# Five instead of six of the eight key tiles of the probabilities turned by the matrix engine in fp32

**Profile.** One profiled execution on the slowest core, in us unless ns is written; L12 is line 12 of the kernel. 1 busy time (PEld: TensorE's weight loads), 2 busy tenths in 40 slices (PEclk: granted clock), 3 DMA queues, 4 the chain that ended last, 5 costly groups with the idle time before them and its releaser, 6 DMA issues.

```text
span 1341.8 us, 34033 instructions
## 1 busy us (share of the span) xinstructions
PE 1247.8 (93%) x11846; PEld 856.3 (64%) x11846; DVE 1154.9 (86%) x2700; ACT 1136.5 (85%) x2227; POOL 899.4 (67%) x1337
## 2 busy tenths in 40 slices
PE   3689998999999999999999999899999999899898
PEld 2456755677656775577755776567765777557555
DVE  6599999888898989889898888988899898887884
ACT  5499888988898888988889888898889888898792
POOL 6656667766687666866677766876668666684562
PEclk8799999999999999999999999999999999999999
DMA  8586647566675665668666675676656667842332
GB/s 260 150 178 141 158 116 146 127 145 159 123 150 132 152 145 133 131 134 162 142 131 134 131 163 127 141 127 154 150 128 141 142 147 149 166 96 68 95 68 56
DMA packets 467082, 184.54 MB, mean 138 GB/s; under 512 B 361568, under 2 KB 456160, under 8 KB 466912
## 3 DMA queue, kind: packets, MB, share of 16 engines
q1 hardware_dynamic: 466336, 181.31, 61.3%
q10 hardware_dynamic: 576, 1.05, 0.4%
HBM read 64.82 MB, written 33.55 MB: 73 GB/s over the span
## 4 chain that ended last, share of the span: by engine, by line
PE 61%; issue 10%; ACT 10%; DVE 8%; POOL 6%; DMA 3%; SPq 1%; DVEq 0%; ACTq 0%; POOLq 0%
PE t_ps L780 16%; PE s_ps L769 11%; PE o_ps L802 9%; PE side_ps L955 7%; PE side_ps L858 4%; ACT probs L1023 3%; PE o_ps L808 3%; PE side_ps L917 3%; PE side_ps L889 2%; ACT probs_t L1031 2%; POOL probs L1425 2%; DVE probs L1248 2%; ACT h L1049 2%; DVE probs L1230 1%; PE o_ps L817 1%
## 5 line engine op out<-in xcount | busy, mean ns | idle before, releaser
L1230 DVE CUSTOM_DVE_ANT_0 probs<-s_ps,mask_add 128x1024 f32<-128x1024 f32 x504 | 615.2, 1221 | 126.4 <-PE s_ps L769 121.1
L1023 ACT ACTIVATE probs<-probs,neg_max 128x1024 f32<-128x1024 f32 x504 | 583.1, 1157 | 94.6 <-DVE neg_max L1230 93.3
L1425 POOL TENSOR_TENSOR probs<-probs 128x256 f16<-128x256 f32 x504 | 349.0, 693 | 336.9 <-DVE probs L1248 336.2
L780 PEld LDWEIGHTS t_ps<-ident,probs 128*128 128x128 f32 x3024 | 352.4, 141 | 176.5 <-issue 77.6
L780 PE MATMUL t_ps<-ident,probs 128*128 128x128 f32 x3024 | 425.0, 275 | 41.1 <-ACT probs_t L1031 33.8
L1031 ACT COPY probs_t<-t_ps 128x512 f32<-128x512 f32 x512 | 298.0, 582 | 47.7 <-PE t_ps L780 41.7
L769 PE MATMUL s_ps<-k_op,q_op 128*128 128x512 f16 x1024 | 308.1, 383 | 12.7 <-DMA k_op<-qk_next 9.2
L1239 DVE COPY probs_t<-t_ps 128x256 f32<-128x256 f32 x512 | 211.2, 413 | 2.4 <-PE t_ps L780 2.0
L802 PE MATMUL o_ps<-probs_t,v_op 128*32 128x256 f32 x3072 | 205.1, 385 | 4.3 <-DVE o L1261 4.1
L1248 DVE CAST probs<-probs 128x256 f16<-128x256 f32 x504 | 186.3, 370 | 1.6 <-ACT probs L1023 1.3
L769 PEld LDWEIGHTS s_ps<-k_op,q_op 128*128 128x128 f16 x1024 | 86.8, 98 | 100.7 <-DVE neg_max L1230 44.1
(11 more groups left out here) (106 smaller groups left out, 1405.0 us busy)
## 6 DMA issues: line engine op xcount, KB each, us to landing
x_in<-in_x SPq DMA_DIRECT2D x62, 256.0 KB, 3.0
probs_t<-probs SPq DMA_TRANSPOSE x512, 2.5
qk_other<-qk SPq DMA_DIRECT2D x32, 256.0 KB, 2.5
out<-base SPq DMA_DIRECT2D x32, 256.0 KB, 2.4
v_next<-m SPq DMA_DIRECT2D x24, 256.0 KB, 2.4
v_op<-v_next SPq DMA_DIRECT2D x16, 384.0 KB, 3.7
qk_next<-qk SPq DMA_DIRECT2D x24, 256.0 KB, 2.6
q_op<-qk_next SPq DMA_DIRECT2D x20, 256.0 KB, 3.6
```

The costliest lines, as they stand in the source:

```text
L780: mm = pe.transpose(t_ps[:, half, P * j:P * j + P], probs_of(u)[:, P * k:P * k + P], ident32[:, :])
L1023: nc.scalar.activation(at, at, ACT.Exp, bias=neg_max[:, u:u + 1], scale=-1.0, accum_out=row_sum[:, u:u + 1]).then_inc(r.sems["exp"], 1)
L1230: nc.vector.tensor_tensor_reduce(out=probs_of(u), in0=s_ps[:, u % 2, :], in1=mask_add[:, 2 * qb + qt, :], scale=-1.0, scalar=3e38, op0=ALU ...
L1425: nc.gpsimd.tensor_tensor(probs16[:, u % 4, 1, :], probs_of(u)[:, KT * P:N], probs16[:, u % 4, 0, :], ALU.subtract).then_inc(r.sems["plo"], 1)
```

**Timings so far.**

| quantity | value |
|---|---|
| time, median of three | 1348.33 us |
| the profiled execution: time, span | 1343.61 us, 1341.8 us |
| busy over the span: PE, DVE, ACT, POOL | 93%, 86%, 85%, 67% |
| busy from 550 to 700 us: PE, DVE, ACT, POOL | 144.88, 133.11, 133.39, 102.96 us of 150 |
| granted TensorE clock from 100 to 1150 us | 1.00 |
| share of the DMA engines from 550 to 700 us | 0.68 |
| DMA turn of the probabilities (128 x 512 fp16): issue on SP, landing | 1.19, 2.5 us |
| DMA turn of h (128 x 1024 fp16): issue on SP, landing | 1.23, 3.3 us |
| cast on DVE at 600.87 us, 256 columns, and at 607.40 us, 512 columns | 0.28, 0.43 us |

**Computes.**

```python
h = relu(layernorm(x))
q, k, v = (split_heads(h @ W.T + b) for W, b in ((Wq, bq), (Wk, bk), (Wv, bv)))
scores = einsum('bhqd,bhkd->bhqk', q, k) / sqrt(32)
attn = softmax(where(adj == 0, -inf, scores))
x = x + einsum('bhqk,bhkd->bhqd', attn, v) @ Wo.T + bo
h = relu(layernorm(x))
mi, mj = h @ Wi.T, h @ Wj.T
x = x + deg * (mi + b) + adj @ mj
```

**Change tried.**

`KT`, the number of key tiles turned by PE in fp32, goes from 6 to 5; three tiles go by fp16 parts and DMA. There are three buffers of parts instead of four, each with its semaphore, counted on across graphs. v's fifth tile is kept in fp32, its sixth in fp16 parts of its own, through a part of `o16`. Small buffers (row maxima, row sums, statistics) become rings.

```diff
-KT = 6
+KT = 5
+V_KEPT = 16, 32, 64, 96
...
+    def turned(self, u):
+        u += UNITS * self.batch
+        return self.sems[f"pt{u % 3}"], 16 * (u // 3 + 1)
...
-        probs16 = sb("probs16", [P, 4, 2, (NT - KT) * P], F16)
+        probs16 = sb("probs16", [P, 3, 2, (NT - KT) * P], F16)
-        neg_max = sb("neg_max", [P, UNITS], F32)
-        row_sum = sb("row_sum", [P, UNITS], F32)
+        neg_max = sb("neg_max", [P, 8], F32)
+        row_sum = sb("row_sum", [P, 16], F32)
-        stats = sb("stats", [P, 16, 6], F32)
+        stats = sb("stats", [P, 4, 6], F32)
+        v16_third = o16[:, :, 1, N - D:N]
...
             def keep_v(r, n):
...
-                else:
+                if 2 * n + 1 == KT:
                     sp.wait_ge(*r.count("vlo", 1))
-                    sp.dma_start(v16_rows, v16).then_inc(r.sems["vkept"], 16)
+                    sp.dma_start(v16_rows[:, :, 0, :], v16_third).then_inc(r.sems["vkept"], 16)
+                elif 2 * n > KT:
+                    sp.wait_ge(*r.count("vlo", 2))
+                    for part in range(2):
+                        sp.dma_start(v16_rows[:, part, 1:, :], v16[:, part, :, :]).then_inc(r.sems["vkept"], 16)
...
             def times_v(r, k, tiles):
...
-                    for i in range(4):
-                        pe.wait_ge(*r.count(f"pt{i}", 16 * (2 * k + 2)))
+                    for u in range(8 * k + 5, 8 * k + 8):
+                        pe.wait_ge(*r.turned(u))
...
             def copy_v(r, n):
...
-                if 2 * n >= KT:
+                if 2 * n + 1 == KT:
+                    nc.scalar.activation(v16_third[:, 0, :], bank[:, D:2 * D], ACT.Copy,
+                                         scale=1.0 / W_SCALE).then_inc(r.sems["vhi"], 1)
+                elif 2 * n > KT:
...
             def probs_hi(r, u):
-                turned = f"pt{u % 4}"
                 dve.wait_ge(*r.count("exp", u + 1))
-                if r.known(turned, u // 4):
-                    dve.wait_ge(*r.count(turned, 16 * (u // 4)))
-                nc.vector.tensor_copy(probs16[:, u % 4, 0, :], probs_of(u)[:, KT * P:N]).then_inc(r.sems["phi"], 1)
+                if UNITS * r.batch + u >= 3:
+                    dve.wait_ge(*r.turned(u - 3))
+                nc.vector.tensor_copy(probs16[:, (UNITS * r.batch + u) % 3, 0, :], probs_of(u)[:, KT * P:N]).then_inc(r.sems["phi"], 1)
...
             def probs_lo(r, u):
                 pool.wait_ge(*r.count("phi", u + 1))
-                nc.gpsimd.tensor_tensor(probs16[:, u % 4, 1, :], probs_of(u)[:, KT * P:N], probs16[:, u % 4, 0, :],
+                halves = probs16[:, (UNITS * r.batch + u) % 3, :, :]
+                nc.gpsimd.tensor_tensor(halves[:, 1, :], probs_of(u)[:, KT * P:N], halves[:, 0, :],
                                         ALU.subtract).then_inc(r.sems["plo"], 1)
```

More of the change, by code:

```diff
@@ L234, in totals @@
             out |= {n: UNITS for n in ("scores", "masked", "exp", "copy0", "copy1", "phi", "plo")}
-            out |= {n: 16 * UNITS // 4 for n in ("pt0", "pt1", "pt2", "pt3")}
             out |= {n: BLOCKS for n in ("pv", "invunit", "inv", "invtp", "invt", "o32", "ohi", "olo")}
@@ L239, in totals @@
             out |= {n: len(self.projections) for n in ("qk32", "qkhi", "qklo")}
-            out |= {"v32": 4, "vhi": 1, "vlo": 1, "vkept": 64,
+            out |= {"v32": 4, "vhi": 2, "vlo": 2, "vkept": V_KEPT[-1],
                     "qkept": 64 + 16 * self.second, "kkept": 64 + 16 * self.second,
@@ L253, in __init__ @@
         self.before = earlier.plan if earlier else None
+        self.batch = earlier.batch + 1 if earlier else -1
         self.next = None
@@ L425, in gnn_kernel @@
             "phi", "plo",
-            "pt0", "pt1", "pt2", "pt3",
+            "pt0", "pt1", "pt2",
             "vhop0", "vhop1",
@@ L621, in keep_v @@
                 if n:
-                    sp.wait_ge(*r.count("vkept", 16 * n))
+                    sp.wait_ge(*r.count("vkept", V_KEPT[n - 1]))
                 if 2 * n < KT:
                     sp.wait_ge(*r.count("v32", n + 1))
-                    sp.dma_start(v_rows[:, 2 * n:2 * n + 2, :],
-                                 copied(r.plan, "v", n).rearrange("p (t c) -> p t c", t=2)).then_inc(r.sems["vkept"], 16)
-                else:
-                    sp.wait_ge(*r.count("vlo", 1))
-                    sp.dma_start(v16_rows, v16).then_inc(r.sems["vkept"], 16)
+                    tiles = min(2, KT - 2 * n)
+                    sp.dma_start(v_rows[:, 2 * n:2 * n + tiles, :],
+                                 copied(r.plan, "v", n)[:, 0:D * tiles].rearrange("p (t c) -> p t c", t=tiles)
+                                 ).then_inc(r.sems["vkept"], 16)
+                if 2 * n + 1 == KT:
+                    sp.wait_ge(*r.count("vlo", 1))
+                    sp.dma_start(v16_rows[:, :, 0, :], v16_third).then_inc(r.sems["vkept"], 16)
[3 more added lines that the diff above has]
+                        sp.dma_start(v16_rows[:, part, 1:, :], v16[:, part, :, :]).then_inc(r.sems["vkept"], 16)
             def load_qk(batch, g, done, which, rows, nodes=slice(0, N)):
@@ L650, in turn_probs @@
                     probs_t16[:, k % 2, hh, :, :, P * qt:P * qt + P].rearrange("p a t q -> p (a t) q"),
-                    probs16[:, u % 4, :, :].rearrange("p a n -> p (a n)")
-                ).then_inc(r.sems[f"pt{u % 4}"], 16)
+                    probs16[:, (UNITS * r.batch + u) % 3, :, :].rearrange("p a n -> p (a n)")
+                ).then_inc(r.turned(u)[0], 16)
             def store(r, i, b):
@@ L1022, in exponentials @@
                 at = probs_of(u)
-                nc.scalar.activation(at, at, ACT.Exp, bias=neg_max[:, u:u + 1], scale=-1.0,
-                                     accum_out=row_sum[:, u:u + 1]).then_inc(r.sems["exp"], 1)
+                nc.scalar.activation(at, at, ACT.Exp, bias=neg_max[:, u % 8:u % 8 + 1], scale=-1.0,
+                                     accum_out=row_sum[:, u % 16:u % 16 + 1]).then_inc(r.sems["exp"], 1)
             def copy_half(r, u):
@@ L1104, in copy_buffer_free @@
                     if 2 * i < KT:
-                        act.wait_ge(*r.count("vkept", 16 * (i + 1) - (0 if use >= 2 else 64)))
+                        act.wait_ge(*r.count("vkept", V_KEPT[i] - (0 if use >= 2 else V_KEPT[-1])))
                     else:
-                        act.wait_ge(*r.count("vlo", 1 - (0 if use >= 2 else 1)))
+                        act.wait_ge(*r.count("vlo", 2 - (0 if use >= 2 else 2)))
                 else:
@@ L1231, in mask_scores @@
                     out=probs_of(u), in0=s_ps[:, u % 2, :], in1=mask_add[:, 2 * qb + qt, :], scale=-1.0,
-                    scalar=3e38, op0=ALU.add, op1=ALU.min, accum_out=neg_max[:, u:u + 1]).then_inc(r.sems["masked"], 1)
+                    scalar=3e38, op0=ALU.add, op1=ALU.min, accum_out=neg_max[:, u % 8:u % 8 + 1]).then_inc(r.sems["masked"], 1)
             def copy_half(r, u):
@@ L1253, in inverse_sums @@
                     dve.wait_ge(*r.count("inv", k))
-                at = 8 * (k % BLOCKS)
+                at = 8 * (k % 2)
                 nc.vector.reciprocal(inv_unit[:, :], row_sum[:, at:at + 8]).then_inc(r.sems["invunit"], 1)
@@ L1272, in statistics @@
                     i = 2 * order + t
-                    nc.vector.bn_stats(stats[:, i, :], source[:, t, :]).then_inc(r.sems["stats"], 1)
+                    nc.vector.bn_stats(stats[:, i % 4, :], source[:, t, :]).then_inc(r.sems["stats"], 1)
                 for t in range(2):
@@ L1276, in statistics @@
                     dve.wait_ge(*r.count("stats", i + 1))
-                    nc.vector.bn_aggr(mean_var[:, i, :], stats[:, i, :]).then_inc(r.sems["moments"], 1)
+                    nc.vector.bn_aggr(mean_var[:, i, :], stats[:, i % 4, :]).then_inc(r.sems["moments"], 1)
             def h_hi(r, order):
@@ L1408, in v_lo @@
                 pool.wait_ge(*r.count("v32", n + 1))
-                pool.wait_ge(*r.count("vhi", 1))
-                nc.gpsimd.tensor_tensor(v16[:, 1, :, :], copied(r.plan, "v", n).rearrange("p (t c) -> p t c", t=2),
-                                        v16[:, 0, :, :], ALU.subtract).then_inc(r.sems["vlo"], 1)
+                pool.wait_ge(*r.count("vhi", n - 1))
+                if 2 * n + 1 == KT:
+                    nc.gpsimd.tensor_tensor(v16_third[:, 1, :], copied(r.plan, "v", n)[:, D:2 * D], v16_third[:, 0, :],
+                                            ALU.subtract).then_inc(r.sems["vlo"], 1)
+                else:
+                    nc.gpsimd.tensor_tensor(v16[:, 1, :, :], copied(r.plan, "v", n).rearrange("p (t c) -> p t c", t=2),
+                                            v16[:, 0, :, :], ALU.subtract).then_inc(r.sems["vlo"], 1)
             def x_bias(r, m):
@@ L1449, in side @@
                 for n in r.plan.piece_at(s, "v", 1):
-                    if 2 * n >= KT:
+                    if 2 * n + 1 >= KT:
                         v_lo(r, n)
```

**Forecast.** PE was taken to bound: 36 us from transposes, 4 from the product with v, 5 from the shorter copy, less 9 for POOL and 7 for the cast, made 29; 5 added gave 34, hence 1314 us, between 1294 and 1337.

**Outcome.** The edit cost 1.8% of the run time.

The kernel became slower: 1369.94 us, the median of four runs (1369.36 to 1374.7), against 1347.87 us for the kernel before on the same chip. The two medians stand in the ratio 1.0164; the ratio over all the runs, which is the measure used from here on, is 1.0176, with a 95% interval of 1.0143 to 1.0209.

What follows compares the result with a forecast made beforehand.

Steps and rivals of the forecast that it cites:

- PE bounds, and gives back 62 us: On PE: one of six fp32 transposes fewer in 504 units saves 55 us, the product with v 7 us more.
- The forecast gain of 34 us: Whole kernel: 29 us from the path's terms, plus 5 because PE is 97% busy through the middle.
- POOL's subtraction costs 9 us and the cast 7: On the path: POOL's 2% share grows by a third, costing 9 us; DVE's wider cast costs 7.
- DVE stays about level: On DVE: the 370 ns cast gains about 75 ns and some more over POOL's work; the 413 ns copy loses about 130.
- The DMA turn should not bind: DMA turn of the parts: claimed not to limit the kernel; no time was charged for it.
- the estimate from h's turn: DMA turn: h's turn, twice as wide, lands in 3.3 us instead of 2.5, so the wider turn should not bind.
- The strongest way to the other side: POOL's longer subtraction delays buffer releases, DVE waits nearly every step: 0.1 us per unit beyond PE's gain, 1360 us; no separate chance.
- ACT has less slack: On ACT: work unchanged, 88% busy in the middle, so less slack; no time put on it.

**Why the prediction was wrong.**

The forecast was 1314 us, 34 us faster; the kernel became 22 us slower.

**The main cause.** The change brought three costs that outweigh what PE gives back. With all three taken away (four buffers of parts, POOL's subtraction on 256 columns, the DMA turn on 512 of 768 columns) the kernel took 0.9879 of the time before; with all three present 1.0176. The costs are thus 3.0%, some 40 us, and what is left of PE's saving is 1.2%, 16 us. Taking back the width of POOL's subtraction alone gave 1.0%, and behind four buffers 1.6% (from 1.0105 to 0.9945). The fourth buffer gave 0.7% alone and 1.3% behind the narrower subtraction (from 1.0076 to 0.9945). The narrower turn gave 0.6 to 0.7% either way. The intervals of the three single runs overlap, so which of the first two is the larger is not clear of noise. The three lie in one chain, cast, subtraction, turn, next cast into the same buffer, so one of them lifted partly moves the wait to the next.

**PE bounds, and gives back 62 us: the single steps right, the path wrong.** PE carried 61% of the chain before, and a set of transposes takes 0.55 us instead of 0.66, as said. PE's busy time, though, fell by 38.5 us and not by 62, and by 51.8 (from 1247.8 to 1196.0) with the three costs lifted. But PE was the first of several engines close together: DVE and ACT were busy 133 of 150 us already. The forecast gain of 34 us had 9 us for POOL's subtraction taken off, so without that cost the same sum gives 43; even with the three costs lifted only 16 showed.

**POOL's subtraction costs 9 us and the cast 7: mis-sized.** The durations were right (930 ns forecast, 934 measured). The price was not. It was worked out from the share that the line held in the chain before, and the order of limits that this share belongs to did not last. Taken back alone, the subtraction's width was worth some 14 us, and some 20 us once the buffers did not hide it.

**"DVE stays about level": wrong by 29 us.** DVE's busy time rose from 1154.9 to 1183.9 us. The copy gave back 69 us, and the cast took 76; the casts of q and k, of o and of h, which the change does not touch, took 23 more (96.0 to 119.4). What the casts of the probabilities show is the likely reason: one that begins under a POOL operation on two tensors stands still, and ends only 214 to 222 ns after POOL's (all 220 casts that began with over 150 ns of POOL's work still to run). The groups of the other three casts before, then after:

```profile
L1297 DVE CAST qk<-qk 128x512 f16<-128x512 f32 x64 | 35.1, 548 | 0.7 <-ACT qk L1077 0.5 <-issue 0.2
L1263 DVE CAST o<-o 128x256 f16<-128x256 f32 x64 | 31.7, 495 | 2.2
L1283 DVE CAST h<-h 128x512 f16<-128x512 f32 x64 | 29.2, 457 | 14.9 <-ACT h L1049 9.3 <-DMA base<-h 5.2
```

```profile
L1317 DVE CAST qk<-qk 128x512 f16<-128x512 f32 x64 | 41.4, 647 | 0.6 <-ACT qk L1095 0.6
L1283 DVE CAST o<-o 128x256 f16<-128x256 f32 x64 | 43.5, 679 | 2.2
L1303 DVE CAST h<-h 128x512 f16<-128x512 f32 x64 | 34.5, 539 | 10.7 <-ACT h L1067 6.2 <-DMA base<-h 4.3
```

With only POOL's subtraction narrowed, these casts fell back to 101.8 us and DVE's busy time by 40.

**"The DMA turn should not bind", and no term for the third buffer: the step that failed most.** Landing took 2.8 us instead of 2.5, in line with the estimate from h's turn. But the buffers had gone from four to three, so that the cast of a unit waits for the landing of the one three before it. The waits came to 35.7 us where they had been 0.2. The sum had no term for the turn or for the third buffer; the buffer was named only within the way in which the time could end on the other side. With the subtraction already at its old width, putting back the fourth buffer and the narrower turn took the kernel from 1.0076 to 0.9879 of the time before, some 26 us.

**The strongest way to the other side** (POOL's longer work holds back the probability buffers and the parts, 1360 us) is what happened in kind, and the kernel came 10 us later still. It had DVE's mask and cast wait in nearly every step, and they did not: of 504 steps the mask waited in 7 for POOL to release a probability buffer, 7.9 us in all, and the cast in 36 for the turn of the parts, 35.7 us; about a third of the casts also stood still behind POOL. Slower by over 0.5% had a chance of 0.10. That 1360 lies so near is partly luck: 0.1 us lost in each of 504 units is 50 us, which beyond what PE gains would give 1398; 1360 comes out only if PE's gain is set against it.

**Where the rest of PE's saving went** can be read, but no run settles it. With the three costs lifted, PE's busy time is 51.8 us less than before and the span only 16.1 less, so PE stands idle 35.7 us more. Nearly all of this is in three waits: for ACT's copies of the turned tiles out of PSUM (33.8 to 53.5 us), for the DMA turn of h (5.2 to 15.0), and, ahead of the output product, for ACT's copy of v out of PSUM (0.4 to 6.3). PE's waits for ACT's copies of the turned tiles before, after, and with the three costs lifted (us in total, times, longest):

```profile
PE t_ps L780 <- ACT probs_t L1031: 33.8, 56, 1.5
```

```profile
PE t_ps L798 <- ACT probs_t L1049: 62.8, 100, 1.4
```

```profile
PE t_ps L798 <- ACT probs_t L1049: 53.5, 88, 1.4
```

The forecast had said that ACT has less slack, and had put no time on it. The waits for h's turn are at the start of each graph, where the chain runs through the second layer's normalisation, POOL, SP and the DMA turn of h. Those of the largest group, again before, after, and with the three costs lifted:

```profile
PE side_ps L917 <- DMA h_t<-h: 5.2, 6, 1.2
```

```profile
PE side_ps L935 <- DMA h_t<-h: 13.7, 7, 3.3
```

```profile
PE side_ps L935 <- DMA h_t<-h: 13.0, 8, 3.0
```

PE gets there earlier and stands. In the third graph of the changed kernel, h's turn is issued at 383.50 us and lands at 387.71; the timeline and the windows (busy us of PE, PEld, DVE, ACT, POOL; then the granted clock, the DMA share and GB/s) show what follows:

```profile
384.67 0.74 PE L798 MATMUL t_ps<-ident,probs 128*128 128x128 f32 x5
387.76 1.09 PE L935 MATMUL side_ps<-w,h_t 128*128 128x512 f16 x3 [2.35 <-DMA h_t<-h]
```

```profile
384.00:388.00 4.00, 1.51 (x10) 0.69 (x9) 3.30 (x10) 3.86 (x9) 2.71 (x4) 1.00 1.17 150
388.20:391.60 3.40, 3.40 (x11) 1.81 (x10) 1.20 (x3) 1.90 (x6) 3.17 (x5) 0.50 1.05 207
```

After 2.35 us without work, TensorE's granted clock goes from 2.4 to 1.2 GHz for 3.4 us. The same happens at 552.0 us in the next graph, after the same wait. Over the run the mean granted clock is 0.985, and 0.991 before; with the three costs lifted it is 0.987. By an estimate from these means and the spans, PE is 20.5 us short of full speed over the run, 12.1 before, and 17.2 with the costs lifted, so the clock can explain some 8 us of the loss at the most. DVE's wider cast, which no run took back, and ACT's place in the order stay open.

Open too is how the subtraction's cost divides between the casts that stand still behind POOL and the parts that POOL hands on later; narrowing it changes both.

**What to carry to other kernels.**

Where several engines are busy near nine tenths, as here, price work that is moved from the one that bounds to the others by what it does to their queues, and not by the share that their lines hold in the present chain: here that share gave 9 us for a step that cost 14 to 20. When an operation is widened and its ring of buffers shortened in one change, the two costs compound: reckon the time from one use of a buffer to the next and compare it with the slack. Work on POOL had a second price here, on every fp32-to-fp16 cast of DVE within SBUF that began under a POOL operation on two tensors.

**What the runs showed of the hardware that was not expected.**

- A cast of DVE from SBUF (384 columns, fp32 to fp16) that starts under a POOL operation on two tensors of 256 columns or more ends about 0.22 us after POOL's end, however late it began (220 casts, 214 to 222 ns). In the kernel before, with casts of 256 columns, it is about 0.15 us (152 of 155 such casts). DVE's copy of 128 columns out of PSUM stays at 231 to 292 ns while POOL is busy 76% of the time.
- A narrower POOL operation alone took 40 us off DVE's busy time, with no DVE instruction changed.
- A DMA turn one and a half times as wide (768 instead of 512 columns of fp16) was issued in 1.22 us instead of 1.19 and landed in 2.8 us instead of 2.5; it raised the queue's share of the DMA engines from 61.3% to 75.3% of the span.
- A wait of 2.35 us of PE for one transfer was followed by 3.4 us at half the granted clock, twice at the same place in successive graphs.
